# Edge loop of a graph layer: pick blocks one quad later, four window offsets per register load

**Profiler page.** How to read it: one execution, slowest core, us unless ns; L and a number is a source line. 1 busy time by engine, 2 the same in 40 slices (tenths; PEclk the granted TensorE clock), 3 DMA queues, 4 the chain that set the end, 5 groups by cost and what they waited for, 6 DMA issues and landing times. The chain is left out here.

```text
span 1975.9 us, 70774 instructions
## 1 busy us (share of the span) xinstructions
PE 1641.9 (83%) x22862; PEld 1276.1 (65%) x22862; DVE 1341.6 (68%) x2623; ACT 393.4 (20%) x640; POOL 1424.3 (72%) x1558
## 2 busy tenths in 40 slices
PE   5898788888887888788878887888888888888885
PEld 3676567666675676666656665766667667666674
DVE  4777667676676676766766766667667667676675
ACT  3212111121121112121211211111111111121121
POOL 4777777777777777777777777777777777777771
PEclk8899889898898898998988988989889889898897
DMA  8222222222222222222222222222222222222222
GB/s 238 63 67 63 69 68 62 65 71 64 64 68 65 67 64 67 69 62 64 71 58 68 61 66 67 60 63 71 59 65 63 66 67 61 61 72 60 63 66 82
DMA packets 127308, 137.78 MB, mean 70 GB/s; under 512 B 74780, under 2 KB 96853, under 8 KB 126679
## 3 DMA queue, kind: packets, MB, share of 16 engines
q0 software_dynamic: 48096, 97.92, 19.9%
q1 hardware_dynamic: 78134, 33.75, 6.7%
q10 hardware_dynamic: 576, 0.05, 0.0%
HBM read 125.14 MB, written 6.43 MB: 67 GB/s over the span
## 5 line engine op out<-in xcount | busy, mean ns | idle before, releaser
L625 POOL DMA_INDIRECT rows<-node_table,src_in x1491 | 1407.3, 944 | 493.8 <-issue 433.9
L905 PEld LDWEIGHTS pss<-tab_sb,x_sb 128*128 128x128 f32 x4704 | 598.2, 207 | 94.8 <-DVE x_sb L749 56.8
L905 PE MATMUL pss<-tab_sb,x_sb 128*128 128x128 f32 x4704 | 648.0, 295 | 0.0
L749 DVE TENSOR_TENSOR x_sb<-picks_in,psx 128x1024 f32<-128x1024 int32 (+1 forms) x294 | 364.1, 1240 | 214.0 <-PE pss L905 207.7
L872 PE MATMUL psw<-a_bd,h 64*128 64x128 f32 x3136 | 298.2, 311 | 109.4 <-DVE msgs L776 96.4
L776 DVE TENSOR_TENSOR msgs<-rows,psw 128x768 f32<-128x768 f32 x392 | 371.4, 947 | 0.0
L872 PEld LDWEIGHTS psw<-a_bd,h 64*128 64x128 f32 x3136 | 220.6, 198 | 184.8 <-DVE msgs L776 90.1
L893 PE MATMUL pss<-msgs,onehot 128*32 128x64 f32 (+1 forms) x12544 | 322.3, 248 | 0.0
L792 DVE TENSOR_TENSOR xT_sb<-xT_sb,psx 128x32 f32 x784 | 146.3, 187 | 247.0 <-DVE xT_sb L792 162.4
L893 PEld LDWEIGHTS pss<-msgs,onehot 128*32 128x32 f32 x12544 | 253.8, 116 | 52.4 <-issue 8.0
L774 DVE TENSOR_TENSOR msgs<-rows,psw 128x256 f32<-128x256 f32 x392 | 164.3, 419 | 130.2 <-PE psw L872 93.3
(11 more groups left out here) (67 smaller groups left out, 345.6 us busy)
## 6 DMA issues: line engine op xcount, KB each, us to landing
rows<-node_table SPq DMA_DIRECT2D x3072, 0.5 KB
rows<-node_table,src_in POOLq DMA_INDIRECT x1491
ef_in<-in_efT SPq DMA_DIRECT2D x100, 96.0 KB
picks_in<-in_picks SPq DMA_DIRECT2D x50, 64.0 KB
attr_in<-in_attr SPq DMA_DIRECT2D x100, 32.0 KB
xT_sb<-in_xT SPq DMA_DIRECT2D x7, 448.0 KB, 8.3
x_sb<-in_x SPq DMA_DIRECT2D x7, 448.0 KB, 8.0
out_T<-xT_sb SPq DMA_DIRECT2D x1, 3136.0 KB, 8.8
```

The source lines that it names most:

```text
L625: pool.indirect_dma_start(out=rows[:, quad_slot(p) + t, :], out_offset=None, in_=table, in_offset=bass.IndirectOffsetOnAxis(ap=src_in[:, b ...
L749: dve.tensor_tensor(pick[:, n, :], picks_in[:, i, :].unsqueeze(1).broadcast_to([P, nt, P]), node_ps[:, n].unsqueeze(2).broadcast_to([P, nt ...
L905: last = nc.tensor.matmul(pss[:, o % 2, CH:CH + F], pick[:, t, :], tab_sb[:, t, :], start=False, stop=(r % 2 == 1 and t == PICK_BLOCKS[r + ...
```

**Starting point.**

| what | before |
|---|---|
| time, median of 3 runs | 1974.23 us |
| time of the profiled execution | 1977.78 us |
| span of the profiled execution | 1975.9 us |
| TensorE (PE) busy, without weight loads | 1641.9 us, 83% |
| VectorE (DVE) busy | 1341.6 us, 68% |
| GpSimd (POOL) busy | 1424.3 us, 72% |
| ScalarE (ACT) busy | 393.4 us, 20% |
| granted TensorE clock, mean | 0.9 of full speed |

**Computes.**

```python
h = jnp.maximum(_layernorm(x, axis=-1), 0.0)
s = s @ W_up_s * inv                        # node table
v = jnp.einsum('nui,uw->nwi', v, W_up_v) * inv
h = jax.nn.silu(edge_feats @ A1 + b1)       # weights of each edge
h = jax.nn.silu(h @ A2 + b2)
tpw = h @ A3
ss = s[sender]                              # gather
vs = v[sender]
...
message = jax.ops.segment_sum(mji, receiver, num_segments=num_nodes) / 10.0
out_s = ms @ W_out_s * inv2
out_v = jnp.einsum('nui,uw->nwi', mv, W_out_v) * inv2
```

**Change tried.** In `iteration` of VectorE, the pick blocks of a step are built one quad later: in quads 2 to 7 of a half, where they were built in quads 1 to 6. The wait names the same step as before. The four offsets of a group of eight tiles are loaded by one call ahead of its four window additions, where each addition had a load of its own.

```diff
+PICK_LAG = RING - PICK_STEPS
...
-WINDOW_LAG = 2 * OW
+OUT_LAG = 2
...
-                    def add_window(j, n):
-
-                        o, i = divmod(n, OW)
-                        (start,) = nc.values_load_multi_w_load_instructions(
-                            start_at[0:1, bass.ds(j * 2 * QB + n, 1)], engines=[mybir.EngineType.DVE],
+                    def load_starts(j, o):
+
+                        return nc.values_load_multi_w_load_instructions(
+                            start_at[0:1, bass.ds(j * 2 * QB + o * OW, OW)], engines=[mybir.EngineType.DVE],
                             min_val=0, max_val=NPAD,
...
+                    def add_window(j, o, i, start):
+
                         if i == 0:
                             dve.wait_ge(out_ready, j * OCTS + o + 1 + OUT_CREDIT)
-                        dve.wait_ge(window_added, j * 2 * QB + n + ADD_CREDIT)
+                        dve.wait_ge(window_added, j * 2 * QB + o * OW + i + ADD_CREDIT)
...
-                            n = 2 * p - WINDOW_LAG
-                            if p % 2 == 0 and not (first and n < 0):
+                            o = p // 2 - OUT_LAG
+                            if p % 2 == 0 and not (first and o < 0):
+                                starts = load_starts(j, o)
                                 for i in range(OW):
-                                    add_window(j, n + i)
+                                    add_window(j, o, i, starts[i])
...
-                            if not last and 1 <= r <= PICK_STEPS:
-                                dve.wait_ge(pick_used, (j * PICKS + half) * PICK_STEPS + r)
-                                pick_blocks(j * PICKS + half + 1, (half + 1) % 2, r - 1)
+                            if not last and r >= PICK_LAG:
+                                dve.wait_ge(pick_used, (j * PICKS + half) * PICK_STEPS + r - PICK_LAG + 1)
+                                pick_blocks(j * PICKS + half + 1, (half + 1) % 2, r - PICK_LAG)
```

More of the change, by code:

```diff
@@ L825, in _ @@
                     iteration(NJ - 1, last=True)
-                    for n in range(2 * LAST_QUADS - WINDOW_LAG, 2 * LAST_QUADS):
-                        add_window(NJ - 1, n)
+                    for o in range(LAST_OCTS - OUT_LAG, LAST_OCTS):
+                        starts = load_starts(NJ - 1, o)
+                        for i in range(OW):
+                            add_window(NJ - 1, o, i, starts[i])
                 @block.tensor
```

**Effect.** The edit hardly moved the run time (-0.21%).

The changed kernel took 1970.95 us (median of 20 runs, 1969.18 to 1973.7), the kernel before 1975.82 us beside it (20 runs). The ratio is 0.9979 with a 95% interval of 0.9973 to 0.9985: faster by 4 to 5 us, where 32 were forecast.

The account below looks back on a forecast made before the run. GpSimd's gathers (some 1862 us) and the TensorE and VectorE ring ran almost level. Near 80 us off the ring was capped by GpSimd's 29 us of waits and about 20 us of the end; about two thirds gave 1942 us, 1927 to 1968.

Parts of the forecast that it names:

- VectorE's wait for a used pick step (207.7 us): In the edge loop, VectorE stands for TensorE to finish a pick step; building blocks one quad later removes nearly all.
- four window additions would take about 1.1 us: On VectorE, one load per group shortens four additions from 1.75 us by 0.6 us, 196 times.
- The 0.76 us: After quad 3, TensorE's transpose was said to stand 0.76 us for VectorE's window additions.
- 0.4 us of each group of eight tiles: Share taken as lying on the TensorE and VectorE ring's path, near 80 us for additions and waits together.
- the block's 1.22 us: VectorE's pick block moves into quad 7, where no block was, and costs about what it frees in quad 1.
- the unlikely other side: Quad 7 becomes bound by VectorE: 1.2 us in each of 49 halves, ending at 1990 us; chance of slower 0.10.
- The floor: Near 1926 us, since GpSimd can give only 29 us of waits and about 20 us of the end.
- all 29 us of GpSimd's waiting: GpSimd's real waiting in the edge loop: 60.0 us behind VectorE's messages less 103 issues.
- the 41 us of work behind the last gather: Work left at the end of the 1975.9 us span by the TensorE and VectorE ring; about 20 us can go.

**Why the prediction was wrong.**

The prediction said 1942 us, 1927 to 1968, for a time of 1970.95 us. The main cause of the small gain is the pick block that the change puts into quad 7 of each half: with both parts of the change kept and that one block of 1.35 us moved on into the next quad 1, the kernel took 1948.23 us, 23 us less.

Two further kernels had one part of the change each. The loads alone: one load of four offsets per group of eight tiles, with the pick blocks in their old quads. The later blocks alone: the blocks one quad later, with a load for each addition as before. A step, below, is the time from one quad's scatter to the next one's, averaged over the loop's 23 iterations.

**Which engine the waits belong to: right, but for one line.** The prediction said that VectorE's wait for a used pick step (207.7 us) would nearly all go, and that four window additions would take about 1.1 us instead of 1.75. In the trace after, the first wait is gone and the additions take 1.13 us. The 0.76 us that it read as the transpose standing for the additions was idle time of the weight loads alone. TensorE's matmuls ran on up to the transpose:

```profile
1017.31 1.13 PE L843 MATMUL ps_mlp<-ef_in,a_bd 16*128 16x512 f32 x4
...
1018.37 0.44 PE L916 MATMUL psx<-identity,sums 128*128 128x128 f32 x2
```

After the change the weight loads still stand 0.76 us there, though the additions end 2.44 us ahead of them.

**What that is worth on the path: mis-sized.** The prediction took 0.4 us of each group of eight tiles as path, near 80 us in all. Where TensorE runs two pick steps in one stretch, its own stream sets the quad: the steps into quads 3 and 5 stayed at 5.55 and 6.99 us, and VectorE's wait for the edge weights grew from 93.3 to 353.7 us. Once the loads were cheap, the wait for a used pick step was worth little: with the loads alone 196.9 us of it stayed, and the steps into quads 4 took 5.67 us, against 5.55 in the full change, where it is gone. Only the steps into quads 4 gained clearly, 0.93 us per iteration of eight groups, 0.12 us a group. And that gain was counted twice: the loads alone gave 0.81 us there, the later blocks alone 0.94, both together 0.93. Either part by itself clears the same delay.

**The block in quad 7: the step that failed.** The prediction said that the block's 1.22 us (this one, the largest, takes 1.35) costs in quad 7 about what it frees in quad 1. In quad 1 VectorE was waiting for TensorE, so taking the block out frees nothing on the path. Quads 6 and 7 have no pick step, TensorE has little to do, and the chain runs through VectorE: messages, one-hot work, four additions, messages of quad 0. A block there is paid in full. With the loads alone the step from the scatter of quad 7 to that of quad 0 inside the loop's body took 3.61 us; with the later blocks added it took 5.16 us. At the loop's edge the block cost nothing: that step took 8.56 us, and 8.54 before. The prediction named quad 7's turning to VectorE, but as the unlikely other side, with the same cost in every half.

The Trainium skill bears on this, in "TensorE: Matmul & The Clock Gate", section "Architectural detail: the array is 16× 32×32, not 1× 128×128", where it calls VectorE's queue strict FIFO. The trace agrees: the edge weights of quad 0 were done at 1027.29 us, and their messages started at 1029.89, after the block, the one-hot work and the additions that stand ahead of them in the program.

**TensorE's clock: a term that the prediction left out.** Waiting for VectorE ahead of quad 0, TensorE was busy for 3.20 of 5.60 us, and its granted clock was 0.54 over the 5.50 us that followed, when the pick step of quad 0 took 3.32 us. With the loads alone the clock stayed at 1.00 in the same place and the step took 2.05 us; its scatter there was at full speed in 16 of 23 iterations, and in none after the full change. So the step into quad 1 shrank too, from 8.55 to 7.36 us. Of the 2.74 us that quads 0 and 1 of the second half lose to the block, 1.55 lie in quad 0 and 1.19 in quad 1. TensorE's standing idle makes up 1.02 us of the first (1.50 less 0.48 us, averages of the traces), and slower matrix work the rest.

**The floor: it counted GpSimd alone.** The prediction put the floor near 1926 us, by taking all 29 us of GpSimd's waiting and about 20 us of the 41 us of work behind the last gather. With the loads alone the gathers did run in 1865 us, as good as the 1862 us that they take without any wait (1491 times 0.944 us and 0.305 us of issue). But 34.6 us stayed behind the last one (span 1943.3, last gather done at 1908.7), as GpSimd had drawn ahead of a slower loop. The prediction's sum has no term for SyncE, which fetches the 128 rows of one tile per iteration with a DMA each. With the loads alone an iteration of SyncE's stream took 77.6 us on average, the 61 gathers 76.2 and the loop 77.35. VectorE, whose trace before shows no wait for SyncE's rows, waited 22.5 us for them, all from the eighth iteration on; SyncE's wait for VectorE fell from 38.5 to 0.2 us. That points to SyncE as the next limit, and no run tested it. It fits what came back elsewhere: of the 2.70 us that quads 4 and the second half's quads 0 and 1 gain per iteration with the loads alone, 1.54 were lost again, 0.73 of them in the iteration's last quad, where SyncE's rows are used, and 0.41 at the loop's edge.

**What each part is worth.** The loads alone took 1948.45 us against 1975.38 us before, the later blocks alone 1974.13 us. Together they took 1970.95 us against 1975.82 us. The later blocks are neutral by themselves and cost about 22 us on top of the loads: alone they pay for quad 7 with the gain in quads 4 and in the quad 1 behind it; with the loads the gain in quads 4 is there already.

**What to carry to other kernels.**

Before work is moved to end a wait, look at which engine limits the place that it leaves and the place that it goes to; a busy share over the whole span (VectorE 68%) hides that the two take turns within one half. An idle engine in front of a wait is free room, and work belongs there: here quad 1 was a place for a block, and in quad 7 it cost its full length and more. When two parts of a change act on the same delay, count that delay once and time each part by itself. And before a floor is named after one engine, look at every stream that runs at nearly the same pace: here GpSimd's gathers and SyncE's rows lay 1.4 us apart in an iteration of 77.

**What the runs showed of the hardware.**

- An addition with a load of its own ahead of it cost 0.43 to 0.45 us of idle time before the third and the fourth of a group; with one load for four the group runs in 1.13 us, which leaves 0.12 us between two of 0.19 us. The load itself took 0.303 us for one offset and 0.344 for four. No busy row shows this cost, only the idle time ahead of L792.
- TensorE's clock fell without any long pause: the pauses ahead of the slow stretch of the changed kernel were 0.93, 0.90 and 0.60 us. The scatter of quad 0 in the second half took over 1 us in all 23 iterations (19 of 23 before); with the loads alone it did so in 7 of 23, when TensorE stood idle for 0.48 us of that step instead of 1.50, on average. The Trainium skill, "TensorE: Matmul & The Clock Gate", section "Part 1: The HAM clock gate (the "warmup" mystery)", says that the slow level is the default and that activity lifts it. The trace agrees: 0.85 while TensorE was busy for 3.20 of 5.60 us, 0.54 after that, and 1.00 again once it had worked through.
- At the loop's edge TensorE stands idle without a wait that the profile shows, 78.4 us in 22 places of the changed kernel, about 3.6 us each. The first half's quad 0, which takes in that pause, took 8.56 us, and the block in quad 7 changed nothing there (8.54 us before); that the pause is the reason was not tried.
- SyncE issued its single rows 0.42 us apart, 128 in an iteration, and each load of 32 row numbers into its registers took about 2.1 us. With the rest of its work that is 76.1 us at the least in the kernel with the loads alone.
